# Weight transposes and bias rows moved into middle strips, the last strip's product by C on two engines, Pool four dB products ahead

### What is the reference?

```python
dA = jnp.exp(jnp.einsum('bld,dn->bldn', delta, A))
dBu = jnp.einsum('bld,bln,bld->bldn', delta, Bm, u)
def step(hst, inp):
    dA_t, dBu_t, C_t = inp
    hst = dA_t * hst + dBu_t
    y = jnp.einsum('bdn,bn->bd', hst, C_t)
    return (hst, y)
_, ys = lax.scan(step, h0, (dA..., dBu..., Cm...))
y = ys.transpose(1, 0, 2) + u * D
y = y * jax.nn.silu(z)
y = y @ out_proj_w
...
y = y * (y @ srw_w + srw_b)
x = x + _layernorm(residual + res_scale * y)
...
gate = fp4_linear(x, w_gate)          # fp4_quant_dequant of x and of w, then x @ w.T
y = fp4_linear(x, w_up)
h = jax.nn.silu(gate) * y
x = x + _layernorm(fp4_linear(h, w_down))
```

### Which lines change?

- `IDLE`, the number of warming transposes ahead of each strip's own, goes from 4 to 2, and to 0 for the last two strips.
- Pool makes four dB products before the loop, not two, and stays four ahead. In each step its product with `E` now comes before the dB product. The weights are scaled at steps 6, 8 and 10, not 10, 11 and 12.
- TensorE transposes the weights at steps 9, 11 and 13, not all three at 13; the output projection's transposes and products come one step earlier. The bias rows (`srb`) come at steps 14 and 15, in other banks, not at 15 and 16. ScalarE copies the weights at steps 10, 12 and 14.
- The product by C of the last strip was one VectorE operation over both halves. Now ScalarE makes the first half as soon as its two transposes are done, and VectorE the second half, from another bank.
- The first `end_states` comes after the fifth group of exponents, not before it.

```diff
--- before.py
+++ after.py
@@ -5,12 +5,14 @@
 
 FILL = (30, 4, 6, 14, 4, 4)
 
-IDLE = 4
+IDLE = 2
+
+AHEAD = 4
 
 WARM = {"hfqT": 70, "hqT": 32}
 
 QUART = 4
-VEC_C = (5, 7, 9, 11, 13, 15)
+VEC_C = (5, 7, 9, 11, 13)
 POOL_P = (8, 9, 10, 11, 12, 13, 14, 15)
 
 
@@ -62,7 +64,7 @@
     DECAY, TURNED = (4, 5), (7, 6)
     BANK = {("hnT", 0): 4, ("hnT", 1): 5, ("sq", 0): 6, ("sq", 1): 7, ("xin", 0, 0): 2, ("xin", 0, 1): 3, ("xin", 1, 0): 4,
             ("xin", 1, 1): 6, "z": 5, ("xp", 0): 1, ("dp", 0): 2, ("xp", 1): 3, ("dp", 1): 4, "bc": 7, "duT": 6,
-            "wM": 1, "oT": 2, "oc": 2, "w0": 3, "w1": 2, "w2": 1, ("sb", 0): 4, ("sb", 1): 3,
+            "wM": 1, "oT": 2, "oc": 2, "w0": 3, "w1": 3, "w2": 2, ("sb", 0): 2, ("sb", 1): 3,
             "hfqT": 1, ("g", 0): 2, ("up", 0): 5, ("g", 1): 6, ("up", 1): 7,
             ("hqT", 0): 2, ("hqT2", 0): 3, ("hqT", 1): 4, ("hqT2", 1): 5, ("down", 0): 1, ("down", 1): 0}
 
@@ -309,15 +311,15 @@
                 row = Bbc[:, state].unsqueeze(1).broadcast_to([P, DT, W])
                 nc.gpsimd.tensor_tensor(dB[:, state % HR], du1[:, :, :], row, ALU.mult).then_inc(S["dB_ready"], 1)
 
-            dB_of(0)
-            dB_of(1)
+            for state in range(AHEAD):
+                dB_of(state)
             for s in range(NS):
-                if s + 2 < NS:
-                    dB_of(s + 2)
                 if EARLY + s < NB:
                     product_of(EARLY + s)
-                if s in (10, 11, 12):
-                    part = s - 10
+                if s + AHEAD < NS:
+                    dB_of(s + AHEAD)
+                if s in (6, 8, 10):
+                    part = (6, 8, 10).index(s)
                     pool.wait_ge(S["wr_ready"], part + 1)
                     nc.gpsimd.tensor_tensor(blocks(wt[:, PART[part]]), blocks(wt[:, PART[part]]), spread(sc_w[:, PBLK[part]]),
                                             ALU.mult).then_inc(S["wq_ready"], 1)
@@ -415,7 +417,7 @@
                 act.wait_ge(S["hT2_ready"], state + 1)
                 if state >= HC:
                     act.wait_ge(S["hc_used"], state - HC + 1)
-                for j in range(C):
+                for j in range(C if state < NS - 1 else 1):
                     last = nc.scalar.activation(hc[:, state % HC, j], bank[TURNED[state % 2]][:, j * DI:(j + 1) * DI],
                                                 ACT.Copy, scale=Ct[:, j, state:state + 1])
                 last.then_inc(S["hc_act"], 1)
@@ -442,17 +444,18 @@
                         act.wait_ge(S["wr_ready"], part)
                     nc.scalar.activation(bank[BANK["wM"]][:, 0:PART[part].stop - PART[part].start], wraw[:, PART[part]],
                                          ACT.Abs, scale=MAGIC).then_inc(S["wM_ready"], 1)
-                if s == 10:
+                if s == 9:
                     act.wait_ge(S["oT_ready"], 1)
                     nc.scalar.activation(outwT[:, :], bank[BANK["oT"]][:, 0:DI], ACT.Copy).then_inc(S["oTe_ready"], 1)
-                if s == 12:
+                if s == 11:
                     act.wait_ge(S["oc_ready"], 1)
                     nc.scalar.activation(outsr, bank[BANK["oc"]][:, 0:DT * DM].rearrange("p (k n) -> p k n", n=DM),
                                          ACT.Copy).then_inc(S["outsr_ready"], 1)
+                if s in (10, 12):
+                    w = (10, 12).index(s)
+                    act.wait_ge(S["wT_ready"], w + 1)
+                    nc.scalar.activation(wguT[:, w, :], bank[BANK[f"w{w}"]][:, 0:F], ACT.Copy).then_inc(S["wT_read"], 1)
                 if s == 14:
-                    for w in range(2):
-                        act.wait_ge(S["wT_ready"], w + 1)
-                        nc.scalar.activation(wguT[:, w, :], bank[BANK[f"w{w}"]][:, 0:F], ACT.Copy).then_inc(S["wT_read"], 1)
                     act.wait_ge(S["wT_ready"], 3)
                     f, m = FT[-1]
                     nc.scalar.activation(flat(wdT[:, 0:NF - 1]), bank[BANK["w2"]][:, 0:f], ACT.Copy).then_inc(S["wT_read"], 1)
@@ -599,9 +602,9 @@
             exponents(2)
             pe.wait_ge(S["E_ready"], 4)
             exponents(3)
-            end_states(0)
             pe.wait_ge(S["E_ready"], 6)
             exponents(4)
+            end_states(0)
 
             for s in range(1, NS + 3):
                 if s <= NS:
@@ -614,27 +617,26 @@
                     if state >= 2:
                         pe.wait_ge(*scaled(state - 2))
                     n = TURNED[state % 2]
-                    warm(n, 16 if state == 0 else IDLE)
+                    warm(n, 16 if state == 0 else IDLE if state < NS - 2 else 0)
                     pe.wait_ge(S["scan_done"], DT * (state + 1))
                     for j in range(C):
+                        into = bank[DECAY[0] if state == NS - 1 and j == 1 else n]
                         for dt in range(DT):
-                            last = transposed(bank[n][:, j * DI + dt * P:j * DI + (dt + 1) * P],
+                            last = transposed(into[:, j * DI + dt * P:j * DI + (dt + 1) * P],
                                               hs[:, state % HSR, dt, j * P:(j + 1) * P])
-                    last.then_inc(S["hT2_ready"], 1)
+                        if j == C - 1 or state == NS - 1:
+                            last.then_inc(S["hT2_ready"], 1)
                 if s >= 3:
                     state = s - 3
                     pe.wait_ge(*scaled(state))
                     for j in range(C):
+                        if state == NS - 1 and j == 1:
+                            pe.wait_ge(S["hc_vec"], len(VEC_C) + 1)
                         for dt in range(DT):
                             last = transposed(bank[Y][:, dt * W + j * P:dt * W + (j + 1) * P],
                                               hc[:, state % HC, j, dt * P:(dt + 1) * P], start=False,
                                               stop=(state == NS - 1 and j == C - 1 and dt == DT - 1))
                     last.then_inc(S["hc_used"], 1)
-                if s in (NS - 1, NS):
-                    j = s - NS + 1
-                    pe.wait_ge(S["row_in"], 16)
-                    pe.wait_ge(S["wT_read"], 1)
-                    nc.tensor.matmul(bank[BANK["sb", j]][:, 0:2 * DM], ones[:, 0:P], srb[:, :], start=True, stop=False)
                 if s in (2, 4, 6):
                     pe.wait_ge(S["E_ready"], 8 + s)
                     exponents(4 + s // 2)
@@ -647,30 +649,37 @@
                 if s == 10:
                     pe.wait_ge(S["wr_ready"], 3)
                     end_states(3)
-                if s == 9:
+                if s == 8:
                     pe.wait_ge(S["outw_in"], 16)
                     pe.wait_ge(S["E_ready"], NB)
                     for dt in range(DT):
                         last = transposed(bank[BANK["oT"]][:, dt * P:(dt + 1) * P], outw[:, dt])
                     last.then_inc(S["oT_ready"], 1)
-                if s == 11:
+                if s == 10:
                     pe.wait_ge(S["oTe_ready"], 1)
                     for dt in range(DT):
                         last = nc.tensor.matmul(bank[BANK["oc"]][:, dt * DM:(dt + 1) * DM], outwT[:, dt * P:(dt + 1) * P], srww,
                                                 start=True, stop=True)
                     last.then_inc(S["oc_ready"], 1)
+                if s in (9, 11):
+                    w = (9, 11).index(s)
+                    pe.wait_ge(S["wq_ready"], w + 1)
+                    if w == 1:
+                        pe.wait_ge(S["wT_read"], 1)
+                    for i, (f, m) in enumerate(FT):
+                        last = transposed(bank[BANK[f"w{w}"]][:, f:f + m], wt[0:m, (w * NF + i) * DM:(w * NF + i + 1) * DM])
+                    last.then_inc(S["wT_ready"], 1)
                 if s == 13:
                     pe.wait_ge(S["wq_ready"], 3)
                     pe.wait_ge(S["outsr_ready"], 1)
-                    pe.wait_ge(S["start_ready"], NQ)
-                    for w in range(3):
-                        for i, (f, m) in enumerate(FT):
-                            if w < 2:
-                                last = transposed(bank[BANK[f"w{w}"]][:, f:f + m], wt[0:m, (w * NF + i) * DM:(w * NF + i + 1) * DM])
-                            else:
-                                last = transposed(bank[BANK["w2"]][0:m, i * DM:(i + 1) * DM],
-                                                  wt[:, 2 * NF * DM + f:2 * NF * DM + f + m])
-                        last.then_inc(S["wT_ready"], 1)
+                    for i, (f, m) in enumerate(FT):
+                        last = transposed(bank[BANK["w2"]][0:m, i * DM:(i + 1) * DM], wt[:, 2 * NF * DM + f:2 * NF * DM + f + m])
+                    last.then_inc(S["wT_ready"], 1)
+                if s in (14, 15):
+                    j = 15 - s
+                    pe.wait_ge(S["row_in"], 16)
+                    pe.wait_ge(S["wT_read"], 2 if j == 1 else 4)
```

(6 more changed lines are left out.)

### What did one profiled run look like?

How to read it: one execution, slowest core, us unless ns; L and a number is a source line. 1 busy time by engine, 2 the same in 40 slices (tenths; PEclk the granted TensorE clock), 3 DMA queues, 4 the chain that set the end, 5 groups by cost and what they waited for, 6 DMA issues and landing times.

```text
span 93.7 us, 1824 instructions; the slowest of 8 cores (91.6 to 93.7 us)
## 1 busy us (share of the span) xinstructions
PE 80.6 (86%) x663; PEld 66.9 (71%) x663; DVE 68.2 (73%) x162; ACT 49.7 (53%) x108; POOL 51.7 (55%) x67
## 2 busy tenths in 40 slices
PE   2999999999899795968999988999799959966840
PEld 2998885567668574758799877976699936954720
DVE  2581399599987996939989999652488852999361
ACT  0914267949787589799796766971110212321100
POOL 5279960004996979989899999300025850110040
PEclk9999999999999999999999999999999999998555
DMA  1985000000665655000000000000000000000000
GB/s 33 169 247 150 0 0 0 7 7 24 199 80 154 193 135 124 0 0 0 7 3 0 0 0 0 7 0 0 0 0 0 7 0 0 3 0 0 0 28 28
DMA packets 3805, 3.76 MB, mean 40 GB/s; under 512 B 506, under 2 KB 2772, under 8 KB 3796
## 3 DMA queue, kind: packets, MB, share of 16 engines
q1 hardware_dynamic: 3236, 3.17, 13.3%
q10 hardware_dynamic: 560, 0.48, 2.7%
HBM read 3.50 MB, written 0.15 MB: 39 GB/s over the span
## 4 chain that ended last, share of the span: by engine, by line
PE 49%; DVE 20%; POOL 11%; ACT 9%; issue 7%; POOLq 1%; DVEq 0%; ACTq 0%
PE bank L485 25%; PE bank L569 7%; POOL dB L310 6%; ACT bank L411 3%; DVE hs L837 3%; POOL wt L322 3%; PE bank L582 2%; PE bank L528 2%; PE bank L519 2%; ACT E L403 2%; PE bank L511 2%; PE bank L716 2%; ACT hc L419 2%; DVE st L857 2%; POOL E L212 1%
## 5 line engine op out<-in xcount | busy, mean ns | idle before, releaser
L485 PE MATMUL bank<-ident 128*128 128x128 f32 x240 | 33.7, 293 | 4.3 <-ACT hc L419 2.6
L485 PEld LDWEIGHTS bank<-ident 128*128 128x128 f32 x240 | 29.3, 151 | 8.3 <-ACT hc L419 3.7
L837 DVE TENSOR_TENSOR_SCAN hs<-bank,h0T,dB 128x256 f32<-128x256 f32 x32 | 21.8, 730 | 1.0 <-ACT bank L411 0.9
L310 POOL TENSOR_TENSOR dB<-du,Bbc 128x512 f32<-128x512 f32 x16 | 20.3, 1276 | 0.0
L411 ACT ACTIVATE bank<-delta,negA 128x256 f32<-128x256 f32 x32 | 14.0, 477 | 4.7 <-DVE hs L837 4.6
L212 POOL TENSOR_TENSOR E<-E,duT 128x512 f32<-128x512 f32 x8 | 10.2, 1276 | 2.0 <-ACT E L403 2.0
L403 ACT ACTIVATE E<-bank 128x512 f32<-128x512 f32 x16 | 9.0, 598 | 2.7 <-PE bank L569 2.7
L485 PE MATMUL bank<-ident,hs 128*128 128x128 f32 x64 | 9.7, 273 | 0.0
L485 PE MATMUL bank<-ident,hc 128*128 128x128 f32 x64 | 9.5, 273 | 0.0
L569 PE MATMUL bank<-diagA,rest 64*128 64x256 f32 x64 | 8.8, 399 | 0.3 <-ACT E L403 0.3
L419 ACT ACTIVATE hc<-bank,Ct 128x256 f32<-128x256 f32 x20 | 8.3, 468 | 0.5 <-PE bank L485 0.5
(11 more groups left out here) (146 smaller groups left out, 115.6 us busy)
## 6 DMA issues: line engine op xcount, KB each, us to landing
Bbc<-b_rows SPq DMA_DIRECT2D x7, 256.0 KB, 4.0
head<-in_head ACTq DMA_DIRECT2D x1, 320.0 KB, 5.3
Bbc<-b_rows SPq DMA_DIRECT2D x2, 128.0 KB, 4.3
wraw<-in_w_down SPq DMA_DIRECT2D x1, 176.0 KB, 4.5
xs<-in_x SPq DMA_DIRECT2D x1, 128.0 KB, 2.5
xs<-in_x ACTq DMA_DIRECT2D x1, 128.0 KB, 3.1
wraw<-in_w_gate SPq DMA_DIRECT2D x1, 128.0 KB, 3.9
wraw<-in_w_up SPq DMA_DIRECT2D x1, 128.0 KB, 3.9
```

The source lines that it names most:

```text
L310: nc.gpsimd.tensor_tensor(dB[:, state % HR], du1[:, :, :], row, ALU.mult).then_inc(S["dB_ready"], 1)
L485: return nc.tensor.matmul(out, src, ident[0:m, 0:m], start=start, stop=stop, is_transpose=True)
L837: nc.vector.tensor_tensor_scan(hs[:, state % HSR, dt], bank[DECAY[state % 2]][:, dt * W:(dt + 1) * W], dB[:, state % HR, dt], h0T[:, q, dt ...
```

### How fast was the old version?

| | |
|---|---|
| time, median of 3 runs | 95.45 us (95.38 to 95.55) |
| profiled execution: its time; span of its slowest core | 95.48 us; 93.7 us |
| spans of the 8 cores | 91.6 to 93.7 us |
| busy: TensorE, VectorE, ScalarE, Pool | 80.6, 68.2, 49.7, 51.7 us |
| scans (line 837), 32 | 21.8 us, 730 ns each |
| dB products on Pool (line 310), 16 | 20.3 us, 1276 ns each |
| warming transposes on TensorE (line 485), 240 | 33.7 us |
| strips: first scan starts; last scan ends | 28.69 us; 62.16 us |
| gated output (`yg`) starts | 65.65 us |
| granted TensorE clock, 34 to 84 us; 84 to 89 us; 89 to 93.7 us | 1.00; 0.71; 0.50 |

### What happened to the run time?

Change in run time: -2.9%.

The changed kernel takes 92.69 us (median; 92.52 to 92.82) against 95.5 us: 2.81 us less, a ratio of 0.9707 with a 95% interval of 0.9687 to 0.9727. The profiled execution took 92.52 us, the span of its slowest core is 90.7 us.

The account below looks back on a forecast made before the run. VectorE was taken to bound the kernel until the fifteenth scan ends, then TensorE, with ScalarE and TensorE pacing the early strips. Terms 0.7 + 1.3 + 0.3 = 2.3 us, from 95.45 to 93.2 us, range 92.3 to 94.8.

Parts of the forecast that it names:

- Behind the last scan: From the last scan's end to the gated output: 3.49 us becomes about 2.2 us, so 1.3 us go.
- The wait ahead of the last scan: Strip 13's product by C no longer waits behind nine weight transposes on TensorE; last scan some 0.7 us earlier.
- The third term: Early strips: Pool's waits for exponentials (2.0 us) and half the warming transposes (0.22 us a strip) shrink; 0.3 us taken.
- The way to a slower result: In the strips: TensorE held for an unscaled weight, or the clock falling early; near 96.5 us, chance 0.08.

### Why was the prediction right, and which of its terms was not?

**The main cause.** The change took work that nobody needed at that place out of TensorE's queue, and TensorE's queue set when the scans and the gate (`yg`, the first step behind the strips) could go on. Half of the outcome is the warming transposes: with them alone cut (4 to 2 a strip, none in the last two) the kernel before went from 95.5 to 93.81 us, and the gate came 1.46 us earlier. The parts, by the gate (46.6 to 44.0 us behind the start of the reversed scan of the step sizes, an instruction in mid-kernel that the change does not touch; strips are numbered from 0). Each is what it adds to those above it:

| part | gate, us | from |
|---|---|---|
| fewer warming transposes | -1.46 | that edit alone on the kernel before |
| weights spread over the strips, Pool four ahead | -1.02 | gap between the starts of the last two scans: 2.89 us with the warmers alone cut, 1.87 us changed |
| bias rows off the stretch behind the last scan | -0.56 | last scan's start to gate: 4.28 us with the warmers alone cut, 3.72 us with rows moved and product whole |
| last product by C on two engines | -0.13 | 3.72 to 3.59 us |
| end states behind the fifth exponents | +0.60 | that order alone put back |

They sum to -2.57 us; measured were -2.61 us at the gate, and -2.81 us of time. Of the difference at the gate, 0.03 us lie in the strips up to 14. The 0.2 us between gate and time lie ahead of the reversed scan or in the spread of the executions, and were not traced further.

**Behind the last scan.** The prediction gave the stretch from the end of the last scan to the gate, with its sixteen transposes, 2.2 us in place of 3.49 us, a gain of 1.3 us. Measured: 2.21 us, a gain of 1.28 us. The sum was right and its parts near: it had 0.44 us for the warmers and 0.69 us for the bias row, and measured were 0.59 us and 0.56 us, with 0.13 us for the split. The last two depend on each other. With the second row alone put back into the changed kernel the stretch grew by 0.77 us, not 0.56; and with that row in place the split brings nothing (4.36 us from the last scan's start to the gate with it, 4.28 us without).

**The wait ahead of the last scan.** The prediction had 0.7 us for the product by C of strip 13 that no longer waits behind nine weight transposes. The gap between the last two scans fell by 0.84 us, to 1.87 us, and it is within 0.01 us of that in each of the six kernels with the weights spread. The mechanism was right, but the prediction added this term to the others as if it stood by itself, and it missed two conditions. Spread alone, with four warmers, the bias rows at their old steps and Pool only two dB products ahead, the weights brought nothing (95.65 us, ratio 1.0031 with an interval that holds 1). First, Pool's scaling of a weight then stands ahead of a dB product that the scan already needs: the scan of strip 14 came 0.57 us late. In the changed kernel with Pool put back to two ahead and to its old order, the scan of strip 9 waited 0.53 us for it, the gate came 0.96 us later, and the time was 93.86 us. Second, the last scan was still 0.27 us early, but TensorE worked without a stop from the warmers of strip 14 to the gate and came to the last strip's transposes no earlier (43.90 us, 43.88 before). An earlier last scan pays only when TensorE is free to take it. What the spread brings with four warmers and Pool four ahead was not measured.

**The third term was mis-sized.** The prediction took 0.3 us for the middle strips, with two reasons side by side: Pool waits less, and two warmers fewer in each strip. Measured: 1.05 us by strip 14 with the warmers alone cut. Nothing of it came from Pool, whose waits for exponentials fell from 2.0 to 0.5 us in the changed kernel: with the end states put back to their old place, the changed kernel's scans up to strip 14 stand within 0.03 us of those with the warmers alone cut. The row to read was ScalarE's wait for the exponent matmuls (`exponents`, on TensorE). In the kernel before, and then in the changed one:

```profile
39.82 0.60 ACT L403 ACTIVATE E<-bank 128x512 f32<-128x512 f32 x1 [0.66 <-PE bank L569]
```

```profile
39.59 0.60 ACT L405 ACTIVATE E<-bank 128x512 f32<-128x512 f32 x1 [0.45 <-PE bank L572]
```

In strips 2, 4 and 6 the exponents stand in TensorE's queue behind the warmers and the strip's transposes, ScalarE waits for them, and its product by C then holds TensorE: a closed loop with the two warmers (0.22 us) in it. The scans of strips 4 and 6 come behind VectorE's rounding of a weight, which waits for ScalarE: 0.86 and 1.48 us before, 0.64 and 1.26 us with the warmers alone cut. In that kernel, the scans came 0.21 us earlier at strip 4, 0.42 us at strip 6, 0.64 us at strip 8. At strip 9 it was 1.08 us: there VectorE had waited 0.42 us for TensorE before its product by C of strip 7, and this went too. From strip 9 to 14 nothing more was won, where VectorE has no gap.

**A cost that the prediction did not count.** It read the new place of the first end states as no term at all. It delays the first scan by 0.61 us, since VectorE waits for the starting states. With the old order put back in the changed kernel, all 0.60 us come back at the gate, and the kernel takes 92.27 us. The middle strips were taken 0.7 us too low, and this cost of 0.6 us was left out; the two errors go against each other, and it is by luck that the sum of 2.3 us came so near to the measured 2.81 us.

**The way to a slower result.** The prediction named an early fall of the clock and a stall of TensorE for an unscaled weight. Neither came in the changed kernel; the 96.5 us that it gave for them had no working behind it. The granted clock was 1.00 from 30 to 81 us, 2.4 GHz, with two warmers a strip as with four, and 0.50, 1.2 GHz, in the last 4.7 us as before. The Trainium skill, in "TensorE: Matmul & The Clock Gate", Part 1, names the same two levels, and the trace agrees. Its Part 4 says of TensorE's transpose mode that the full clock does not engage for it; by that rule the strips, whose TensorE work is mostly transposes, should have lost it. The trace does not bear that out: 1.00 from 30 to 60 us, and 1.00 through 70 transposes in a row behind the gate (65.2 to 73.0 us, core 0), so the measurement decides.

### What carries over to other kernels?

Instructions that only keep an engine busy are free only where that engine has slack: look whether another engine's wait ends on that engine, in each stage, before and behind them. Moving side work earlier needs stock on the engine that prepares it; here a 0.84 us scaling held a scan for 0.53 us, and the scalings together the gate for 0.96 us, with two products in hand, and nothing with four. A wait that is taken away ahead of one engine pays only when the next engine is free: read both queues before adding the terms. When a change reorders the filling of a pipeline, cost the first item by itself: 0.6 us lost there stayed lost over sixteen strips.

### What was not expected of the hardware?

Counted from an instruction in mid-kernel, the eight cores repeat each other to about 0.05 us over 40 us, in each of the kernels above, while the starts of their reversed scans differ by 1.4 us in one execution (17.68 to 19.05 us before). A half-microsecond effect that the intervals of the times cannot settle is plain in such a stretch. The way from the gate to VectorE's last output differs by core: 25.05 us on the cores whose clock fell latest and 25.7 us on those whose clock fell earliest (core 0, at 92.2 us, and core 3, at 86.1 us, before), so the moment at which the clock falls at the kernel's end goes with up to 0.7 us on a core, with no change in the code.
